# A hyperbolic graph layer: shorter coefficient chain and nodes' part, VectorE's program of the edges' pass without a loop

**Trace summary.** One profiled execution on the slowest core, in us unless ns is written; L12 is line 12 of the kernel. 1 busy time (PEld: TensorE's weight loads), 2 busy tenths in 40 slices (PEclk: granted clock), 3 DMA queues, 4 the chain that ended last, 5 costly groups with the idle time before them and its releaser, 6 DMA issues. The chain is left out here.

```text
span 8260.6 us, 92108 instructions
## 1 busy us (share of the span) xinstructions
PE 5414.6 (66%) x22602; PEld 3835.7 (46%) x22603; DVE 4265.3 (52%) x12420; ACT 2307.5 (28%) x4457; POOL 3552.3 (43%) x3280
## 2 busy tenths in 40 slices
PE   2875777777379577789946666249965645653671
PEld 1553555655346444454534444126644434432561
DVE  9002788888722677554557777851134434443003
ACT  1222444444112233221124444113322212220220
POOL 4767777777422277300024444000017727742430
PEclk9998777777579898888967666659987777775796
DMA  2443433333221566400012222000013323321341
GB/s 56 117 110 91 125 106 108 106 105 104 54 71 42 92 185 185 112 1 9 11 48 64 64 60 57 2 8 12 12 43 101 103 56 100 103 62 57 114 125 68
DMA packets 412789, 629.37 MB, mean 76 GB/s; under 512 B 160612, under 2 KB 281543, under 8 KB 412426
## 3 DMA queue, kind: packets, MB, share of 16 engines
q0 software_dynamic: 176192, 350.67, 16.7%
q1 hardware_dynamic: 236234, 275.07, 11.1%
HBM read 483.04 MB, written 141.49 MB: 76 GB/s over the span
## 5 line engine op out<-in xcount | busy, mean ns | idle before, releaser
L748 POOL DMA_INDIRECT conv_rows<-rows_b,end_dst x832 | 818.7, 984 | 1388.3 <-SPq L2488 1135.3
L780 DVE TENSOR_TENSOR acc<-acc,ps 125x257 f32 (+1 forms) x1664 | 701.5, 422 | 763.7 <-PE ps L2534 575.5
L2534 PE MATMUL ps<-conv_rows,conv_weight_of 128*125 128x256 f32 x1664 | 629.4, 559 | 528.4 <-DMA conv_rows<-rows_b,end_dst 374.2
L748 POOL DMA_INDIRECT hyp_rows<-rows,end_dst x416 | 410.8, 987 | 960.8 <-SPq L2049 493.0
L2534 PEld LDWEIGHTS ps<-conv_rows,conv_weight_of 128*125 128x125 f32 x1664 | 474.5, 293 | 683.2 <-issue 416.4
L311 POOL DMA_INDIRECT records_src<-by_src_edge_stage,by_src_edge_slot x400 | 565.8, 1415 | 499.0 <-DMA by_src_edge_stage<-edge_rows 381.4
L748 POOL DMA_INDIRECT gat_rows<-rows,end_dst x416 | 504.5, 1213 | 255.1 <-PE ps L1057 132.3
L475 POOL DMA_INDIRECT records_dst<-front_back,front_dst_addr x400 | 499.7, 1249 | 263.5 <-issue 263.5
L1373 PE MATMUL ps<-xT,experts_w 128*128 128x500 f32 (+1 forms) x1344 | 547.4, 544 | 56.8 <-DMA experts_w<-in_L_ffn_w 32.2
L748 POOL DMA_INDIRECT mpnn_rows<-rows_b,end_src x416 | 457.5, 1100 | 278.3 <-POOLq L1565 151.8
L1527 ACT ACTIVATE experts_hid<-ps,experts_consts 128x500 f32<-128x500 f32 (+1 forms) x448 | 302.3, 678 | 937.1 <-PE ps L1373 830.2
(11 more groups left out here) (572 smaller groups left out, 10747.1 us busy)
## 6 DMA issues: line engine op xcount, KB each, us to landing
mpnn_edge<-records_src SPq DMA_DIRECT2D x104, 512.0 KB, 4.0
edge_rows<-front_edge_ring SPq DMA_DIRECT2D x100, 503.9 KB
by_src_edge_stage<-edge_rows SPq DMA_DIRECT2D x100, 503.9 KB
xT<-in_L_ffn_w SPq DMA_DIRECT2D x68, 512.0 KB
conv_rows<-rows_b,end_dst POOLq DMA_INDIRECT x832
front_attr<-in_edge_attr SPq DMA_DIRECT2D x100, 125.0 KB
rows_b<-acc SPq DMA_DIRECT2D x3, 3125.0 KB
second_w<-in_L_ffn_w SPq DMA_DIRECT2D x1, 8192.0 KB
```

The lines of the kernel that those rows point to most:

```text
L748: pool.indirect_dma_start(out=rows[:, n % U, t, :], out_offset=None, in_=table, in_offset=bass.IndirectOffsetOnAxis(ap=ends[:, n * G + t:n ...
L780: dve.tensor_tensor(here, here, S.ps[0:P, t % banks, 0:width], ALU.add).then_inc(added, 1)
L2534: pe.matmul(S.ps[0:P, t, 0:D], weight_of[:, q.slot, t, :], rows[:, q.slot, t, :], start=True, stop=True).then_inc(summed, 1)
```

**Old kernel.**

| what | value |
|---|---|
| median of three runs | 8269.71 us |
| the profiled execution | 8262.33 us |
| its span in the profile | 8260.6 us |
| VectorE busy over the span | 4265.3 us (52%) |
| first and last dot of the edges' pass (line 2085) | 4276.8 and 5173.5 us |
| start of the nodes' part (line 2264), its last sweep ends | 5193.4 and 5440.6 us |
| 200 us of the edges' pass (from 4600): PE, DVE, ACT, POOL busy | 129.33, 149.60, 93.80, 87.92 us |
| 250 us of the nodes' part (from 5193): PE, DVE, ACT, POOL busy | 30.24, 213.57, 28.28, 0.00 us |

**Computes.**

```python
def mobius_add(x, y, c):
    x2, y2 = (_sqnorm(x), _sqnorm(y))
    xy = jnp.sum(x * y, axis=-1, keepdims=True)
    num = (1.0 + 2.0 * c * xy + c * y2) * x + (1.0 - c * x2) * y
    den = 1.0 + 2.0 * c * xy + c * c * x2 * y2
    return num / jnp.maximum(den, MIN_NORM)
def logmap(p, base, c):
    sub = mobius_add(-base, p, c)
    sn = _norm(sub)
    sc = jnp.sqrt(c)
    return 2.0 / (sc * _lam(base, c)) * _artanh(sc * sn) * sub / sn
...
msg = logmap(x_src, x_dst, c) * edge_weight[:, None]
agg = jax.ops.segment_sum(msg, dst, num_segments=N)
u = expmap(agg, x, c)                      # tanh, then mobius_add(x, second)
h = mobius_matvec(weight, u, c)            # norm, artanh, u @ W.T, norm, tanh
b_ball = expmap0(jnp.broadcast_to(bias, h.shape), c)
h = mobius_add(h, b_ball, c)
h_tan = jax.nn.relu(logmap0(h, c))
h = expmap0(h_tan, c)
return project(h, c)
...
x = x + _L2_gnn_ref(_layernorm(x, axis=-1), L2_gnn_weight, L2_gnn_bias, edge_index, edge_weight)
```

**Modification.** The 41 steps of the coefficients become 32: products, offsets and comparisons are folded into neighbouring instructions, the first coefficient is written straight into the rows, and Ln and Exp are one request, as are two Ln of 1+p and 1-p in place of a Ln of their ratio. VectorE's program of the pass is written out for all 52 groups. In the nodes' part, six sweeps of dots are left of ten; dots no longer wait for the one just before; the bias is the 26th column of the small tiles; scaling sweeps are folded into coefficients or given to ScalarE, which also empties the product's banks and applies the ReLU; TensorE begins a block when its u is there, not when all are.

```diff
                     ch.link(dve.scalar_tensor_tensor(S.x[:], S.acc[:, :, 0:D], 0.0, S.x[:], ALU.max, ALU.add))
-def coefficients(c, dve, b, X, Y, V, w, ask):
...
+def coefficients(c, dve, b, al, X, Y, V, w, ask):
     tt, ts, stt = dve.tensor_tensor, dve.tensor_scalar, dve.scalar_tensor_tensor
-    den, rd, A, B, s2, s2m, r1, s, p, m, r2, cw, large = (b(k) for k in range(13))
-    c.step(stt(A, V, -2.0, Y, ALU.mult, ALU.add))
+    den, rd, A, B, s2, s2m, r1, p, m, r2, cw, plus, minus = (b(k) for k in range(13))
+    s = den
+    c.step(stt(A, V, 2.0, Y, ALU.mult, ALU.subtract))
     c.step(ts(B, X, -1.0, 1.0, ALU.mult, ALU.add))
     c.link(tt(den, X, Y, ALU.mult))
-    c.step(tt(s2, A, X, ALU.add))
+    c.step(tt(s2, X, A, ALU.subtract))
     c.link(stt(den, V, -2.0, den, ALU.mult, ALU.add))
-    c.step(ts(rd, den, 1.0, MIN_NORM, ALU.add, ALU.max))
...
+    c.step(stt(cw, B, MIN_NORM, w, ALU.max, ALU.mult))
+    c.link(ts(rd, den, 1.0, MIN_NORM, ALU.add, ALU.max))
     c.link(dve.reciprocal(rd, rd))
-    c.step(ts(A, A, 1.0, None, ALU.add))
...
+    c.step(stt(den, den, 1.0, rd, ALU.add, ALU.mult))
+    c.link(stt(s2, s2, 0.0, rd, ALU.max, ALU.mult))
+    c.step(tt(cw, cw, rd, ALU.mult))
+    c.link(stt(s2, den, 0.0, s2, ALU.max, ALU.mult))
     c.link(ts(s, s2, 1e-18, None, ALU.max))
-    def series():
-
+    def half_of_series():
         c.link(ts(s2m, s2, 0.05, None, ALU.min))
         c.link(ts(r1, s2m, 1.0 / 11, None, ALU.mult))
-        c.link(stt(r1, r1, 1.0 / 9, s2m, ALU.add, ALU.mult))
...
+        for k in (9, 7):
+            c.link(stt(r1, r1, 1.0 / k, s2m, ALU.add, ALU.mult))
+    ask(((ACT.Ln, p, s, 0.0, 1.0), (ACT.Exp, p, p, 0.0, 0.5)), half_of_series)
     c.link(dve.reciprocal(m, p))
-    c.link(stt(m, s, 0.5, m, ALU.mult, ALU.mult))
...
+    c.link(tt(m, s, m, ALU.mult))
+    c.link(tt(m, m, p, ALU.add))
+    c.link(ts(p, m, 0.5, 1.0 - 2.0 ** -23, ALU.mult, ALU.min))
+    def series():
+        c.step(dve.reciprocal(m, m))
+        for k in (5, 3):
+            c.link(stt(r1, r1, 1.0 / k, s2m, ALU.add, ALU.mult))
+    ask(((ACT.Ln, plus, p, 1.0, 1.0), (ACT.Ln, minus, p, 1.0, -1.0)), series)
+    c.link(tt(r2, plus, minus, ALU.subtract))
+    c.link(tt(r2, r2, m, ALU.mult))
+    c.link(stt(r2, r2, -1.0, r1, ALU.add, ALU.subtract))
+    c.link(stt(r2, s2, 0.04, r2, ALU.is_gt, ALU.mult))
     c.link(tt(r1, r1, r2, ALU.add))
-    c.link(tt(cw, cw, r1, ALU.mult))
-    c.step(stt(A, A, -1.0, cw, ALU.mult, ALU.mult))
+    c.link(stt(cw, r1, 1.0, cw, ALU.add, ALU.mult))
+    c.step(stt(al, A, 1.0, cw, ALU.subtract, ALU.mult))
     c.link(tt(B, B, cw, ALU.mult))
-    return A, B
...
 def hyperbolic(nc, S, A):
...
-    COEF = 41
+    COEF = 32
     with phase(nc, "hyp") as (sb, sem):
...
                     for t in range(NB):
...
-                    ch.sync()
+                    ch.link(dve.tensor_copy(S.x2[:], nodes[:, :, D]))
                     dve.sem_inc(filled, 1)
...
                         c.meanwhile = fill_some
                         asked = [0]
-                        def ask(func, out, in_, scale, gap):
+                        def ask(work, gap):
                             if isinstance(q.n, int) and q.n < 2:
-                                jobs.append((func, out, in_, scale))
+                                jobs.append(work)
                             asked[0] += 1
                             dve.sem_inc(act_ask, 1)
                             gap()
-                            dve.wait_ge(act_done, q.n * 3 + asked[0])
+                            dve.wait_ge(act_done, q.n * 4 + 2 * asked[0])
                         dve.wait_ge(dotted, 2 * (q.n + 1) * (G + 1))
                         if more:
                             columns(q.next())
-                        al, be = coefficients(c, dve, lambda k: cols[:, h, k, :], X[:, h], Y[:, h], V[:, h], wts[:, h],
-                                              ask)
-                        c.link(dve.tensor_copy(rows[:, q.slot, :, D], al))
+                        coefficients(c, dve, lambda k: cols[:, h, k, :], rows[:, q.slot, :, D], X[:, h], Y[:, h],
+                                     V[:, h], wts[:, h], ask)
                         dve.sem_inc(ready, 1)
...
                     pipeline(dve, (0, lambda q: one_hots(dve, S, q, onehot_b, local, selected)),
-                             (0, first_dots), (1, coefs))
+                             (0, first_dots), (1, coefs), written_out=True)
...
                                summed, added)
                 def _(act):
                     def answer(q):
                         h = q.slot % 2
-                        for n, (func, out, in_, scale) in enumerate(jobs[3 * h:3 * h + 3]):
-                            act.wait_ge(act_ask, q.n * 3 + n + 1)
-                            act.activation(out, in_, func, scale=scale).then_inc(act_done, 1)
+                        for n, work in enumerate(jobs[2 * h:2 * h + 2]):
+                            act.wait_ge(act_ask, q.n * 2 + n + 1)
+                            for i, (func, out, in_, offset, factor) in enumerate(work):
+                                if i and in_ is work[0][1]:
+                                    act.wait_ge(act_done, q.n * 4 + 2 * n + 1)
+                                act.activation(out, in_, func, bias=offset, scale=factor).then_inc(act_done, 1)
                         act.wait_ge(ready, q.n + 1)
                         for t in range(G):
                             v = rows[:, q.slot, t, 0:D]
...
 with phase(nc, "hypn") as (sb, sem):
...
+        v, cols = sb("v", [P, NB, D]), sb("cols", [P, 22, NB + 1])
...
+        junk = sb("junk", [P, 4, D])
+        loaded, u_ready, turned, turned_out, product, emptied, factors, scaled, joined, rectified = (
+            sem(x) for x in ("loaded", "u_ready", "turned", "turned_out", "product", "emptied", "factors", "scaled",
+                             "joined", "rectified"))
...
+        acc = S.acc[:, :, 0:D]
+        nodes_only, both = slice(0, NB), slice(0, NB + 1)
+        (x2, V, Y, X, n2, n2b, un, unb, c1, c2, rd, p, pb, m, mb_, at, g, s2m, r1, plus, minus, by) = range(22)
+        def col(k, part=nodes_only):
+            return cols[:, k, part]
+        def one(k, t):
+            return cols[:, k, t:t + 1]
...
             def _(dve):
...
+                made = [0]
+                def ask(*work, gap=None):
+                    jobs.append(work)
...
+                    if gap:
+                        gap()
...
+                def dot(out, a, b):
+                    ch.step(dve.tensor_tensor_reduce(junk[:, made[0] % 4, :], a, b, 1.0, 0.0, ALU.mult, ALU.add, out))
+                    made[0] += 1
+                    if made[0] >= 4:
+                        dve.wait_ge(dve_step, ch.base + ch.n - 3)
+                def root(at_p, at_m, out, sq, width, gap=None):
+                    sq, rough, inv, fine = (cols[:, k:k + width, :] for k in (sq, at_p, at_m, out))
+                    ch.link(ts(fine, sq, MIN_NORM ** 2, None, ALU.max))
+                    ask((ACT.Sqrt, rough, fine, 0.0, 1.0), gap=gap)
+                    ch.link(dve.reciprocal(inv, rough))
+                    ch.link(tt(inv, inv, fine, ALU.mult))
+                    ch.link(tt(rough, rough, inv, ALU.add))
+                    ch.link(ts(fine, rough, 0.5, None, ALU.mult))
+                def ratio(sq, norm):
...
+                    ask((ACT.Ln, col(plus), col(p), 1.0, 1.0), (ACT.Ln, col(minus), col(p), 1.0, -1.0), gap=expand)
+                    ch.link(tt(col(plus), col(plus), col(minus), ALU.subtract))
+                    ch.link(stt(col(plus), col(plus), 0.5, col(m), ALU.mult, ALU.mult))
+                    ch.link(stt(col(plus), col(plus), -1.0, series, ALU.add, ALU.subtract))
+                    ch.link(stt(col(plus), sq, 0.04, col(plus), ALU.is_gt, ALU.mult))
+                    ch.link(stt(series, series, 1.0, col(plus), ALU.add, ALU.add))
...
+                    ch.link(tt(col(rd), Xc, Yc, ALU.mult))
+                    ch.link(stt(col(rd), Vc, 2.0, col(rd), ALU.mult, ALU.add))
+                    ch.step(stt(col(c1), Vc, 2.0, Yc, ALU.mult, ALU.add))
+                    ch.link(ts(col(rd), col(rd), 1.0, MIN_NORM, ALU.add, ALU.max))
+                    ch.step(ts(col(c2), Xc, -1.0, 1.0, ALU.mult, ALU.add))
+                    ch.link(dve.reciprocal(col(rd), col(rd)))
+                    ch.step(stt(col(c1), col(c1), 1.0, col(rd), ALU.add, ALU.mult))
+                    ch.link(tt(col(c2), col(c2), col(rd), ALU.mult))
+                ch.step(dve.memset(cols[:], 0.0))
...
+                dve.wait_ge(loaded, 32)
+                ch.step(dve.tensor_copy(col(x2), S.x2[:]))
+                dot(one(n2, NB), bias[:], bias[:])
...
+                    dot(one(n2, t), acc[:, t, :], acc[:, t, :])
+                ch.sync()
+                def toward_senders():
+                    for t in range(NB):
+                        dot(one(V, t), S.xn[:, t, :], acc[:, t, :])
```

(211 more changed lines are left out.)

**Predicted.** The prediction took VectorE to bound the hyperbolic layer in both parts. From 8270 us it took 94 us for the edges' pass (1.8 us times 52 groups) and 118 us for the nodes' part: 8058, given as 8060 us, between 8010 and 8115.

**Outcome.** The kernel now needs 3.4% less time.

The kernel after takes 7981.19 us, the median of four runs (7978.73 to 8004.14), against 8271.77 us for the kernel before in the same comparison: a ratio of 0.9656 with a 95% interval of 0.9633 to 0.9679. That is 291 us less; 210 were forecast, and the time lies under the range of 8010 to 8115 us.

What follows compares the result with a forecast made beforehand.

Steps and rivals of the forecast that it cites:

- some 0.2 us for waits and loop turns: Edges' pass: saving from waits and loop turns, some 0.2 us of the 1.8 us forecast a group.
- The feared stall: Edges' pass: written-out VectorE program stalls loading instructions, some 4 us or more a group, about 8300 us; slower: 0.02.
- The nine steps: Edges' pass: nine fewer coefficient steps, linked ones starting 0.20 us apart, save about 1.6 us a group.
- TensorE's fixed interval: Edges' pass: the 3.55 us from a group's one-hot to TensorE's first sum stay.
- The nodes' part: Nodes' part, 247 us long: fewer dots, scaling sweeps, product's stage and small steps together save 118 us.
- the dots: Nodes' part: ten sweeps of 25 dots become six, about 0.43 us a dot: 117 to 64 us, 53 us less.
- The other terms of this part: Nodes' part: scaling sweeps net 20 us less, product's stage 30 us, small steps, bias and ScalarE's answers 15 us.

**Why the prediction was right in its direction and wrong in its size.**

**The main cause.** The kernel became 291 us faster because three things came off VectorE, which bounds the hyperbolic layer: the loop of its program in the edges' pass, nine of 41 coefficient steps in each group of edges, and half the nodes' part. The kernel after with only the loop put back took 8070.3 us and with only the old nodes' part put back 8117.5 us, against 7989.3 us for the kernel after in the same comparison. So the loop is worth 8070.3 - 7989.3 = 81 us and the nodes' part 128 us, and of the 282.8 us to the kernel before (8272.1) 74 are left for the steps. The single executions with the loop put back lie between 8051.9 and 8079.3 us, so its 81 us are uncertain by 10 to 20; by the traces 69 of them lie in the edges' pass.

**The step that failed: "some 0.2 us for waits and loop turns".** The prediction gave the waits and the loop that the written-out program saves 0.2 us a group, 10 us over 52 groups. The loop alone measured 81 us, 1.6 us a group. With the old 41 steps it was worth even more: the kernel before with nothing changed but VectorE's pass written out took 8151.7 us, 120 us less. The missing 71 us are nearly the whole distance between the forecast 210 and the 282.8 us of that comparison. The evidence was in the trace of the kernel before. Its first eight groups are written out as well and from the third on start 15.1 to 15.7 us apart, while looped groups start 17.2 us apart and every fourth 19.9 us after its predecessor. The prediction took one undisturbed looped group as its base and priced only the steps inside it; it compared no looped group with a written-out one of the same trace.

**What a loop costs here.** Two things. Between two turns VectorE issues nothing for 2.6 to 3.4 us (21 gaps in three traces), and such a passage costs 3.9 us in all. Every looped group costs another 0.7 us in the kernel after. Both prices come from a run in which the loop had two turns over 20 groups instead of eleven over 4: its pass was 794.2 us, against 831.9 with eleven turns and 762.8 with none. The likely reason for the second is that group numbers, waits and addresses are worked out in registers: the profiled execution with the eleven-turn loop had 91192 instructions and the written-out one 89057, 49 more for each looped group. In the timeline of the looped kernel before, a dot starts 0.16 us after the copy in front of it:

```profile
4733.81 0.16 DVE L2080 COPY hyp_X<-ps 128x1 f32<-128x1 f32 x1
4733.97 0.42 DVE L2085 CUSTOM_DVE_ANT_0 hyp_junk<-ps,hyp_rows 128x256 f32<-128x256 f32 x1
```

Written out, with the same 41 steps, it starts 0.07 us after it:

```profile
4668.43 0.15 DVE L2080 COPY hyp_X<-ps 128x1 f32<-128x1 f32 x1
4668.50 0.41 DVE L2085 CUSTOM_DVE_ANT_0 hyp_junk<-ps,hyp_rows 128x256 f32<-128x256 f32 x1
```

No run shows that this is the reason: in a loop of one turn, which would have kept such values without a passage, they were compiled into constants (7989.3 us).

The Trainium skill, in "Runtime: NRT & Kernel Launch", section "Instruction fetch mechanics", says that a taken branch to a place outside the fetched window makes the engine wait for instructions to be loaded, and that unrolling is preferred for this reason. The traces agree as far as they go: a gap of 2.6 to 3.4 us stands between any two turns and none of this kind in the written-out pass. The queue that loads instructions (packets, MB, share) moved 2.33 MB in the kernel before and 1.94 MB in the kernel after:

```profile
q14 instruction: 284, 2.33, 0.1%
```

```profile
q14 instruction: 237, 1.94, 0.1%
```

Not all of the difference comes with the turns: it moved 2.21 MB with eleven turns in the kernel after, and still 2.07 MB with two. No run separates the branch from the loading. The Trainium skill, in "Advanced Engine Details and Errata", section "Control Flow Timing", puts a compare-and-branch at about 108 ns; the gap measured here is some 25 times that, so the branch by itself does not explain it.

**The feared stall.** The prediction's way to a slower kernel was that 52 written-out groups would stall on the loading of instructions, at 4 us a group. It was the other way round: the looped pass has the gaps, and the written-out one has none. Nor does the sum give the 8300 us stated for it: 52 groups at 4 us are 208 us, and 8058 + 208 = 8266.

**The nine steps.** Forecast 1.6 us a group, 83 us. With the loop kept 74 us are left for them (65 in the pass by the traces), with the loop gone only 34: the kernel before with its pass written out took 8151.7 us, and with the 32 steps besides 8117.5. The two savings overlap: looped groups without a gap take 17.2 us with 41 steps and 15.4 written out, 1.8 us more, and with 32 steps 15.9 and 14.9, 1.0 more (some of it is the aftermath that the 3.9 us of a passage hold already). Why a step costs more inside the loop is not shown. These figures are for the steps and the merged requests to ScalarE together. In 400 us of the pass, VectorE was busy 12.5 us a group with 41 steps written out (324.9 us in 26 groups) and 11.7 with 32 (317.2 in 27), so the steps freed 0.7 us there, not 1.6. And waits grew: the lines below are VectorE's waits from 4500 to 4900 us, in the kernel after (in all, times, longest).

```profile
DVE acc L780 <- PE ps L2148: 44.8, 76, 1.2
DVE hyp_cols L1954 <- ACT hyp_cols L2112: 8.7, 26, 0.4
DVE hyp_X L2042 <- PE ps L2137: 7.7, 20, 0.6
```

The last two are 16.4 us in 27 groups, 0.6 us a group. The kernel before with its pass written out shows for the same two places:

```profile
DVE hyp_cols L1960 <- DVE hyp_cols L1957: 4.6, 26, 0.2
...
DVE hyp_X L2080 <- PE ps L2173: 0.4, 2, 0.2
```

That is 5.0 us in 26 groups, 0.2 us a group. VectorE now reaches ScalarE's answer and TensorE's look-ups before they are there.

**TensorE's fixed interval.** The forecast that the 3.55 us from a group's one-hot to its first sum would stay was right: it is 3.55 us after the change, and VectorE waits 1.18 us in it instead of 1.35.

**The nodes' part.** Forecast 118 us, measured 128 us; the mechanism was right. The term that was too small is the dots: they were put at 0.43 us each once they no longer wait for one another, and they start every 0.35 us, which makes 151 dots 12 us shorter than forecast. The other terms of this part came out 2 us under their forecast together.

**What to carry to other kernels.**

Where a loop and a written-out prologue run the same work, compare their groups in the trace of the kernel as it is: the difference is the price of the loop, and here it was the largest term that the prediction missed. On an engine that is the bound and issues many short instructions, count the passages from turn to turn and the register instructions of the looped program as work of their own. Savings on one engine are not added up: once one of them brings it to a partner's answers, the next is partly paid back as waits.

**What the runs showed of the hardware that was not expected.**

- Between two turns of a loop VectorE issued nothing for 2.6 to 3.4 us, with 4 groups a turn and with 20 (2.92 us), and this cost 3.9 us of the pass with what followed.
- A program written out over 52 groups loaded fewer instruction bytes than the loop: 1.94 MB against 2.33 MB, and 2.21 MB when the loop was put back into the kernel after.
- A dot of 256 columns that takes 0.42 us lets the next one start after 0.35 us if the next does not wait for it, and after 0.47 us if it does.
- A loop of one turn was compiled into constants and ran as the written-out program (89060 against 89057 instructions, 7989.3 against 7981.2 us).
